# Projection stage of a two-layer attention and expert kernel: chunk 0's q and k first, v last, ones products in TensorE's first waits

**Profile.** One profiled execution on the slowest core, in us unless ns is written; L12 is line 12 of the kernel. 1 busy time (PEld: TensorE's weight loads), 2 busy tenths in 40 slices (PEclk: granted clock), 3 DMA queues, 4 the chain that ended last, 5 costly groups with the idle time before them and its releaser, 6 DMA issues.

```text
span 602.6 us, 8767 instructions
## 1 busy us (share of the span) xinstructions
PE 521.8 (87%) x2717; PEld 252.4 (42%) x2717; DVE 357.1 (59%) x1044; ACT 255.5 (42%) x402; POOL 202.1 (34%) x403
## 2 busy tenths in 40 slices
PE   7866988989999886999687689999899999879993
PEld 4432332333432353677443333323333324437782
DVE  3879579878740266222787776778778303742227
ACT  3431544655476541442023335346465764313320
POOL 6322433322132025674241134233131220175740
PEclk7995679999999999999787758689999999889997
DMA  8267440004035550231404660000030356112316
GB/s 284 70 194 229 144 141 2 2 2 125 11 119 141 149 175 22 88 100 66 146 17 157 213 216 29 2 3 0 11 118 19 110 145 194 57 43 71 104 58 208
DMA packets 44837, 60.06 MB, mean 100 GB/s; under 512 B 6717, under 2 KB 38301, under 8 KB 44792
## 3 DMA queue, kind: packets, MB, share of 16 engines
q1 hardware_dynamic: 40936, 50.63, 27.3%
q0 software_dynamic: 3584, 8.36, 4.4%
q10 hardware_dynamic: 272, 0.52, 0.2%
HBM read 43.57 MB, written 15.73 MB: 98 GB/s over the span
## 4 chain that ended last, share of the span: by engine, by line
PE 60%; DVE 15%; issue 14%; ACT 5%; POOL 3%; DMA 2%; DVEq 0%; POOLq 0%; ACTq 0%; SPq 0%
PE banks L1293 11%; PE banks L1231 9%; PE banks L1278 8%; PE banks L1526 6%; PE banks L1544 5%; PE banks L1221 4%; PE banks L1332 4%; ACT probs L741 3%; DVE rowmax_a L964 3%; PE banks L1312 3%; DVE dump L960 2%; DVE x_sb L906 2%; DVE work_all L930 2%; PE banks L1207 2%; PE banks L1300 1%
## 5 line engine op out<-in xcount | busy, mean ns | idle before, releaser
L741 ACT ACTIVATE probs<-banks 128x1024 f32<-128x1024 f32 (+2 forms) x160 | 143.8, 938 | 93.4 <-PE banks L1278 91.6
L1231 PE MATMUL banks<-arena 96*128 96x512 bf16 (+3 forms) x384 | 121.7, 378 | 27.4 <-DVE rowmax L960 15.7
L960 DVE CUSTOM_DVE_ANT_0 dump<-banks,mask 128x128 bf16<-128x128 f32 (+3 forms) x256 | 117.6, 486 | 31.5 <-PE banks L1231 29.1
L964 DVE TENSOR_REDUCE rowmax_a<-banks 128x1 f32<-128x512 f32 x128 | 88.0, 687 | 18.4 <-PE banks L1231 16.7
L1278 PE MATMUL banks<-arena 99*128 99x512 bf16 (+3 forms) x384 | 93.9, 347 | 5.0 <-ACT probs L741 4.1
L595 POOL TENSOR_SCALAR_AFFINE_SELECT probs<-probs 128x256 f32<-128x256 f32 x128 | 50.4, 405 | 139.1 <-ACT probs L741 139.1
L1293 PE MATMUL banks<-probs,arena 128*17 128x512 f32 (+3 forms) x768 | 84.1, 515 | 0.0
L1231 PEld LDWEIGHTS banks<-arena 96*128 96x128 bf16 x384 | 39.2, 103 | 99.3 <-DVE rowmax L960 44.2
L1278 PEld LDWEIGHTS banks<-arena 99*128 99x128 bf16 x384 | 31.7, 102 | 54.0 <-ACT probs L741 21.4
L1168 DVE TENSOR_TENSOR probs<-work_all,banks 128x176 f32<-128x176 f32 x32 | 10.8, 338 | 58.7 <-ACT work_all L856 58.7
L1526 PE MATMUL banks<-arena,work_all 128*128 128x352 f32 x128 | 43.3, 461 | 0.5 <-ACT work_all L849 0.5
(11 more groups left out here) (133 smaller groups left out, 650.4 us busy)
## 6 DMA issues: line engine op xcount, KB each, us to landing
arena<-wgu_dram SPq DMA_DIRECT2D x32, 352.0 KB
part_dram<-parts_all SPq DMA_DIRECT2D x24, 256.0 KB, 3.0
arena<-part_dram SPq DMA_DIRECT2D x32, 192.0 KB, 3.0
arena<-wdown_dram SPq DMA_DIRECT2D x32, 176.0 KB
arena<-part_dram SPq DMA_DIRECT2D x32, 128.0 KB, 2.8
probs<-y_dram SPq DMA_DIRECT2D x16, 256.0 KB, 4.4
arena<-part_dram SPq DMA_DIRECT2D x32, 64.0 KB, 2.6
y_dram<-work_all SPq DMA_DIRECT2D x8, 256.0 KB, 3.1
```

Source lines behind the costliest of these rows:

```text
L741: nc.scalar.activation(probs(n, j, heads)[:, :, 0:width], head_scores(a, s, j, heads), ACT.Exp, scale=HD ** -0.5).then_inc(s2_read, 1)
L960: nc.vector.tensor_tensor_reduce(out=dump[:, n % 2, 0:width], in0=scores, in1=mask[:, S - width:S], scale=1.0, scalar=NEG, op0=ALU.add, op ...
L964: nc.vector.tensor_reduce(out=rowmax_a[place], in_=scores, axis=AX.X, op=ALU.max).then_inc(s1_read, 1)
L1231: nc.tensor.matmul(bank(turn_bank(w))[:, 0:width], qk_st[0:SR, g, 0, c, j, t % CT * P:(t % CT + 1) * P], qk_st[0:SR, g, 1, first // HALF, ...
```

**Timings so far.**

- median of 3 runs: 599.81 us
- lowest, highest: 598.69, 603.4 us
- profiled execution: 604.4 us, span 602.6 us
- mean granted TensorE clock: 0.906
- PE busy: 521.8 us (87%)
- DVE busy: 357.1 us (59%)
- ACT busy: 255.5 us (42%)
- POOL busy: 202.1 us (34%)

**Computes.**

```python
x = x + attn(_layernorm(x), Wq, Wk, Wv, Wo)          # layer 0; layer 1 has its own weights
x = x + _ffn(_layernorm(x), ...)                     # 16 experts of width 176, top 2, and 2 shared
...
q, k, v = (proj(Wq), proj(Wk), proj(Wv))             # 16 heads of 16
q = q * cos + rotate_half(q) * sin
k = k * cos + rotate_half(k) * sin
scores = jnp.einsum('bhqd,bhkd->bhqk', q, k) / math.sqrt(HD)
scores = jnp.where(causal, -jnp.inf, scores)
attn = jax.nn.softmax(scores, axis=-1)
out = jnp.einsum('bhqk,bhkd->bhqd', attn, v)
```

**Patch.** In both layers TensorE transposes all eight tiles and makes all four pairs before it makes v; the eight v tiles now come last. All sixteen uses of the side banks alternate between banks 5 and 4. VectorE's `rope_products` is cut into `rope_half` (one half's product) and `rope_second` (the sum), and its order around them is another; ScalarE casts both first parts of chunk 0, then both middle parts, before it copies any v. SyncE stores the parts in the order hi, mid, lo of both pairs, then loads group 0 of both. GpSimd takes tile 6's deviation ahead of pair 0's subtraction. Before the wait for each of tiles 1, 2 and 3, TensorE runs six 128x128 products of ones, of which nothing is used.

```diff
-SIDE_XT = [0, 1, 2, 3, 8, 9, 10, 11]
-SIDE_V = [4, 5, 6, 7, 12, 13, 14, 15]
+SIDE_XT = [0, 1, 2, 3, 4, 5, 6, 7]
+SIDE_V = [8, 9, 10, 11, 12, 13, 14, 15]
+CLOCK_SIDE = 6
         def side_bank(r):
-            return 5 - r % 2 if r < SIDE_V[CT] else 7 - 3 * (r % 2)
+            return 5 - r % 2
             def stack_chunk(l, c):
                 k, q = 2 * c, 2 * c + 1
-                sp.wait_ge(hi_ready, l * PAIRS + k + 1)
-                store_part(k, "hi")
-                sp.wait_ge(mid_ready, l * PAIRS + k + 1)
-                store_part(k, "mid")
-                sp.wait_ge(low_ready, l * PAIRS + k + 1)
-                store_part(k, "lo")
-                sp.wait_ge(hi_ready, l * PAIRS + q + 1)
-                store_part(q, "hi")
+                for part, ready in (("hi", hi_ready), ("mid", mid_ready), ("lo", low_ready)):
+                    sp.wait_ge(ready, l * PAIRS + k + 1)
+                    store_part(k, part)
+                    sp.wait_ge(ready, l * PAIRS + q + 1)
+                    store_part(q, part)
                 sp.wait_ge(part_stored[k], 16 * PARTS * (l + 1))
                 load_stack(k, 0)
-                sp.wait_ge(mid_ready, l * PAIRS + q + 1)
-                store_part(q, "mid")
-                sp.wait_ge(low_ready, l * PAIRS + q + 1)
-                store_part(q, "lo")
-                load_stack(k, 1)
                 sp.wait_ge(part_stored[q], 16 * PARTS * (l + 1))
                 load_stack(q, 0)
-                load_stack(q, 1)
-                for g in range(2, NG):
+                for g in range(1, NG):
                     load_stack(k, g)
                     load_stack(q, g)
 ... GpSimd
                 deviation(2 * l, 5)
+                deviation(2 * l, 6)
                 rope_first(l, 0)
-                deviation(2 * l, 6)
                 deviation(2 * l, 7)
 ... ScalarE
                 high(l, 0)
+                for t in range(CT, NT):
+                    copy_side_xT(l, t)
+                high(l, 1)
+                middle(l, 0)
+                middle(l, 1)
                 for t in range(CT):
                     copy_v(l, t)
-                copy_side_xT(l, 4)
-                copy_side_xT(l, 5)
-                middle(l, 0)
-                copy_side_xT(l, 6)
-                copy_side_xT(l, 7)
-                high(l, 1)
-                middle(l, 1)
                 high(l, 2)
 ... VectorE
-            def rope_products(l, p):
+            def rope_half(l, p, f):
                 c, w = p // 2, work[:, p % 2]
                 table = (rope_sb[:, :, :] if l == 0 else rope_sb[:, ::-1, :])[:, :, c * HALF:(c + 1) * HALF]
-                if l == 0:
+                if l == 0 and f == 0:
                     dve.wait_ge(rope_loaded[c], 16)
+                if p >= 2 and f == 0:
+                    dve.wait_ge(low_ready, l * PAIRS + p - 1)
+                dve.wait_ge(qk_done, (l * PAIRS + p) * 2 + f + 1)
+                both = bank(pair_bank(p, f)).rearrange("p (o n) -> p o n", o=1).to_broadcast([P, 2, HALF])
+                to = w[:, 1:3] if f else w[:, 0:4:3]
+                nc.vector.tensor_tensor(to, both, table, ALU.mult).then_inc(rope_mul, 1)
+
+            def rope_second(l, p):
+                w = work[:, p % 2]
                 dve.wait_ge(rope_mul, (l * PAIRS + p) * 2 + 2)
                 nc.vector.tensor_tensor(w[:, 1], w[:, 1], w[:, 3], ALU.add).then_inc(rope_add, 1)
 ...
                 more_moments(4)
                 more_moments(5)
-                rope_products(l, 0)
-                more_moments(6)
-                more_moments(7)
                 normalize(2 * l, 4)
                 normalize(2 * l, 5)
-                rope_products(l, 1)
-                rest(l, 0)
+                rope_half(l, 0, 0)
+                more_moments(6)
+                rope_half(l, 0, 1)
+                rope_second(l, 0)
+                more_moments(7)
+                rope_half(l, 1, 0)
                 normalize(2 * l, 6)
                 normalize(2 * l, 7)
+                rope_half(l, 1, 1)
+                rope_second(l, 1)
+                rest(l, 0)
+                rest(l, 1)
                 low(l, 0)
-                rest(l, 1)
                 low(l, 1)
-                rope_products(l, 2)
-                rope_products(l, 3)
+                for p in (2, 3):
+                    rope_half(l, p, 0)
+                    rope_half(l, p, 1)
+                    rope_second(l, p)
 ... TensorE
+            def keep_clock(n, b):
+                for _ in range(n):
+                    nc.tensor.matmul(bank(b)[:, 0:P], ones_b[:, :], ones_b[:, :], start=True, stop=True)
+
             def side_wait(l, r):
-                if r == SIDE_V[CT]:
-                    pe.wait_ge(rope_mul, (l + 1) * 2 * PAIRS)
-                elif r >= 2:
+                if r >= 2:
                     pe.wait_ge(side_copied, l * SIDES + r - 1)
                 elif l > 0:
                     pe.wait_ge(shared_added, (l - 1) * NT + 2)
             def side_xT(l, t):
                 r = SIDE_XT[t]
+                side_wait(l, r)
+                if 0 < t < CT:
+                    keep_clock(CLOCK_SIDE, side_bank(r))
                 pe.wait_ge(xn_ready, 2 * l * NT + t + 1)
-                side_wait(l, r)
 ...
                 product_qk(l, 0)
                 product_qk(l, 1)
-                for t in range(CT):
-                    side_v(l, t)
                 for t in range(CT, NT):
                     side_xT(l, t)
                 product_qk(l, 2)
                 product_qk(l, 3)
-                for t in range(CT, NT):
+                for t in range(NT):
                     side_v(l, t)
```

More of the change, by code:

```diff
@@ L1369, in shared_early @@
                     last.then_inc(shared_up, 1)
-            def keep_clock(n, b):
-                for _ in range(n):
-                    nc.tensor.matmul(bank(b)[:, 0:P], ones_b[:, :], ones_b[:, :], start=True, stop=True)
             pe.wait_ge(ones_ready, 1)
```

**Outcome.** The edit saved 1.2% of the run time.

| | before | after |
|---|---|---|
| median | 600.59 us (11 runs) | 592.7 us (11 runs) |
| lowest, highest | 596.42, 608.41 us | 590.26, 599.14 us |
| profiled execution, its span | 604.4, 602.6 us | 590.26, 588.5 us |
| pass 1 begins, layer 0 | 40.62 us | 34.21 us |
| first q/k product to pass 1, layer 0 | 30.03 us | 23.56 us |

The ratio of after to before is 0.9879, 95% interval 0.984 to 0.9918: 1.2% faster, between 4.9 and 9.6 us of 600.59. The two profiled executions lie 14.1 us apart, more than the medians, since the one of before was among its slower ones and the one of after its fastest. So the stages are compared here, and the whole times by the medians.

What follows compares the result with a forecast made beforehand. The prediction took a chain across engines (products, rope, casts, stores, reloads) ahead of pass 1 to bound the two projection stages. It summed 599.8 - 6 (layer 0) - 3 (layer 1) to about 591 us, range 586.5 to 597 us.

Steps and rivals of the forecast that it cites:

- the 1% that was given a chance of 0.72: Whole kernel: faster by over 1% was given 0.72, within 1% 0.23, slower by over 1% 0.05.
- The sum for layer 0: Layer 0's projection stage: pass 1 near 34.5 instead of 40.6; estimate 6 us, or 3.5 if the clock falls as before.
- The other chain: Layer 0's casts, stores and reloads: the first stack lands about 6 us earlier, and pass 1 with it.
- v's place: Layer 0, TensorE: chunk 1's transposes no longer wait behind v, which moves into the wait for stores and reloads.
- Layer 1: Layer 1's projection stage: chunk 1's products near 316 instead of 320.41, at the lower clock; estimate 3 us.
- The slip of pair 0's second rope product: Layer 1, VectorE: two normalizations and a combine stand ahead of this product, which slips about 1.6 us.
- v held up by ScalarE's copies around a cast: Layer 1: v, held by its copies around pair 2's cast, ends near 332 instead of 335.36.
- The ones products: Layer 0, TensorE: they fill the idle between the first transposes and keep the higher clock, some 2.5 us less.
- The strongest way to slower: Both layers: longer sparse stretch leaves TensorE at its lower clock deep into attention, giving back 9 us and 4 more: 604 us.

**Why the prediction was right, and where its reasons were off.**

**The main cause.** The kernel was forecast at 591 us and took 592.7 us, 7.9 us less than before by the medians. The main cause is the new order in which the feeding engines serve TensorE: without VectorE's part of it the whole gain is gone. VectorE normalizes chunk 1's tiles ahead of, and among, chunk 0's rope products. TensorE starts chunk 1's q and k after 9.4 us instead of 16.6 in layer 0, and after 15.2 instead of 20.1 in layer 1, counted from chunk 0's first product. In layer 0, 3.5 of these 7.2 us are v, which no longer stands between, and 2.35 the clock; but with VectorE's old order alone put back, v's new place brought nothing, since TensorE waited 5.11 us for the normalizations instead and chunk 1's products began 14.6 us behind the first. Pass 1 of layer 0 began 7.8 us later than in the kernel after, layer 1's projection stage was 5.3 us longer, and the kernel took 602.9 us. The order of SyncE's stores and loads is its necessary partner: with the old one alone put back, v was done and TensorE waited 2.57 and 0.97 us for the first stack; that kernel took 599.23 us. The two effects don't add up to the whole, since pass 1 starts at the later of two ends, v on TensorE and the landing of the stack. In the kernel after, these lie 0.5 us apart in layer 0, so a loss on either side is felt almost at once. That the feeding engines' orders are enough by themselves is not shown: a kernel with only them changed had a ratio to before of 0.9889 (0.9782 to 0.9996), but the stages of its one profiled execution were 0.8 us longer and 1.6 us shorter than before.

**How clear of 1% it is.** The interval of the result, 0.8% to 1.6% faster, reaches below the 1% that was given a chance of 0.72.

**The sum for layer 0.** Forecast 6 us, measured 6.4 us at the start of pass 1 (40.62 to 34.21) and still 5.9 us at layer 1's first transposes (293.12 to 287.19). On TensorE it splits cleanly: 2.35 us from the first q/k block (9.45 to 7.10), 1.4 us from a shorter stretch between it, less the v tiles, and chunk 1's block (3.74 to 2.33), and 2.74 us from the wait ahead of v's second half, which is gone. Together 6.5 us, what the stage became shorter by. The other chain kept step, as was forecast: the first stack landed at about 33.7 instead of 40.4.

**A term that was not named.** That 2.74 us wait was for the banks: chunk 1's v went into the rope pairs' banks and had to wait for the last rope product. All of v now alternates on the side banks, and its wait is for ScalarE's copies only. In layer 1 this gave another 1.4 us. The prediction had the end of the stage right but counted it by the stack's landing and by v filling the wait for stores and reloads, and did not name the banks. By the landing times, freeing the banks alone would have brought layer 0 at most 0.3 us, since the stack landed only so long before pass 1; with the stack 6.7 us earlier, the wait would have held pass 1 up. No run changed the banks alone.

**The step that was worth less than said: v's place.** The prediction said that chunk 1's transposes no longer wait behind v, among other things, and that v moves into the wait for the reloads. The second half held: v ran from 27.02 to 34.38 us while the stack was stored and reloaded until about 33.7. The first half brought chunk 1's products forward, but not pass 1 by as much. With chunk 0's v put back ahead of those transposes they began 3.4 us later in layer 0, the stages were 1.7 us longer and 0.7 us shorter, and the kernel took 593.62 us, ratio 0.9885 against 0.9879. Layer 0 is the clean case, as layer 1's products ran at a higher clock in that execution. Even its 1.7 us are in good part ScalarE's, whose copies of v came ahead of a cast and held the first load back by 1.4 us. In the kernel after, TensorE's blocks from the first product to pass 1 are 7.10, 7.10 and 7.36 us of 23.56 with 2.3 us between the first two, so what order they are done in counts for little as long as TensorE does not wait. v last by itself is even a risk: with VectorE's old order, TensorE had nothing left to do for 5.11 us, the granted clock was 0.50 at the next transposes, and layer 0's stage was longer than before the change (31.35 against 30.03 us).

**Layer 1.** Forecast 3 us, measured 3.95. The slip of pair 0's second rope product was foreseen as 1.6 us and is 1.59 us (6.28 us behind the first product before, 7.87 after). It cost nothing that the rows show, since what TensorE waits for next is the normalization of tiles 6 and 7. It did not remove that wait: TensorE still idled 4.01 us for tiles 6 and 7, where it was 4.53 with chunk 0's v done in between. The fourth microsecond is in chunk 1's block, 8.75 us instead of 9.85: the idle before it ended sooner, and fewer of its instructions ran at the lower clock. The forecast had left it at the lower clock. It also had v held up by ScalarE's copies around a cast, which did not happen: the 32 v instructions took 7.36 us in both layers, with no wait among them. Pass 1 of layer 1 began when v ended, 1.9 us behind the landing of its stack.

**The ones products.** They were to hold the clock in layer 0 for some 2.5 us. The granted clock of 10.6 to 17.8 us is 1.00, before it was 0.75 up to 20.1 us, and the block is 2.35 us shorter. In all five profiled kernels that have them that block took 7.10 or 7.11 us, in the three without them 8.62 to 9.45. Taken out alone, layer 0's stage was 1.8 us longer. Added alone to the kernel before, they shortened it by 2.0 us, and the whole time did not measurably move (ratio 0.9989, 0.9953 to 1.0025, so by no more than some 2.8 us). They start no product later: 10.59 before, 10.65 after. The Trainium skill, TensorE: Matmul & The Clock Gate, section What's actually happening, says that "the default state is throttled, and activity releases the throttle". Layer 0 agrees: with TensorE busy for 3.88 of 6.60 us ahead of the block the granted clock was 0.84, with 4.61 it was 1.00. In layer 1 TensorE was busy for 3.92 of 7.00 us there, and the clock was down to a mean of 0.62.

**VectorE's crowding beside GpSimd.** VectorE's first remainder (a subtraction, 128x1024 f32) takes 2.29 us beside GpSimd's rope subtraction, which began 0.57 us before it in the kernel before, and 1.22 us alone. It is so in both kernels; the change neither gains nor loses by it. The Trainium skill, SBUF — State Buffer, section SBUF: two separate sides, describes a shared port pair with an exclusive lock, held for the whole instruction, between a GpSimd operation and one of VectorE with two SBUF inputs. The durations here agree with VectorE waiting for GpSimd: the remainder is 1.07 us longer, and GpSimd's subtraction still had 1.20 us to run when it began.

**What reached the end.** The two stages are 10.4 us shorter in the profiled executions, the medians 7.9 us. The forecast of 9 us lies between, and the time forecast, 591 us, is 1.7 us below the median. The strongest way to slower, a clock that stays low deep into attention, did not come: the 19.4 us from pass 1's start in layer 0 have a granted clock of 0.64 in both kernels, the 40 us behind them 0.79 in both. Whether 2 us were given back later can't be settled: the same kernel before took a span of 594.7 us in an execution with a mean clock of 0.928 and 607.4 us in one with 0.895, far more than that difference. The 14.1 us between the two profiled spans is in good part this: in attention of layer 1 the kernel before had a stretch of 15 us at half clock (380 to 395 us, granted 0.52) that the profiled execution of after had not.

**What to carry to other kernels.**

When one engine is fed by several, look first at what ended its idle time, and move that instruction forward on its own queue. Reordering the fed engine's own work brought little here (1.7 us of 23.56) where it hardly waited, and exposed a wait of 5.11 us that other work had filled. Where two chains end at one point, look at when each of them ends, and move both. And where a block waits for a buffer, see whether another buffer is free sooner: in one kernel here such a wait was followed by a fall of the clock.

**What was not expected of the hardware.**

A wait of 2.7 us on TensorE could cost more than itself. In a kernel with only the feeding engines' orders changed, sixteen v instructions took 6.72 us behind it in layer 0, at a granted clock of 0.54, and 6.39 us in layer 1 behind 3.42 us. In the kernel before, behind an equal wait of 2.74 us and an equal block of products at full clock, they took 3.69 us at 1.00. Each kernel was profiled in one execution, and what tells the two apart is not settled here.
